# A graph network layer pair whose last step takes 384 nodes instead of 768

### What does this kernel compute?

```python
def _edgeconv(x, src, dst, wa, ba, g, be, rm, rv, wb, bb):
    x_i = x[dst]
    x_j = x[src]
    m = jnp.concatenate([x_i, x_j - x_i], axis=-1)
    m = jax.nn.relu(m @ wa.T + ba)
    m = (m - rm) * (g * jax.lax.rsqrt(rv + BN_EPS)) + be
    m = m @ wb.T + bb
    return jax.ops.segment_sum(m, dst, num_segments=x.shape[0])
...
h = _edgeconv(x, src, dst, w1a, b1a, g1, be1, rm1, rv1, w1b, b1b)
h = jax.nn.relu(h)
h = h / jnp.maximum(jnp.linalg.norm(h, axis=-1, keepdims=True), NORM_EPS)
return _edgeconv(h, src, dst, w2a, b2a, g2, be2, rm2, rv2, w2b, b2b)
...
x = _layernorm(x + _L0_gnn_ref(x, edge_index, ...), axis=-1)
```

### Which lines change?

The last step handles one half, the last 384 nodes, so 224 nodes are computed twice instead of 608. Loads, turns, products, marks and sums of that step take one half; only the two gathers of that half are made; messages keep both halves' width in the later vector operations. The last rows go out in one store instead of two; in the second layer ScalarE normalises two of their tiles and VectorE one, instead of three each. Loops that ran to the last step stop four steps earlier, and those four steps are written out behind them (TensorE and VectorE in the second layer, ScalarE in both; TensorE's last loop of the first layer, of two steps, is written out too).

```diff
-    OVERLAP = STEPS * STEP - N
+    OVERLAP = LAST * STEP + SUB - N
...
+    def last_rows(t):
+
+        return t[N - SUB:N, :].rearrange("(p t) c -> p (t c)", t=TILES)
+
+    def is_last(i):
+
+        return isinstance(i, int) and i == LAST
+
+    def halves(i):
+
+        return range(1 if is_last(i) else HALVES)
...
                 def store_last():
                     sp.wait_ge(L["stored"][1], loads(LAST - 1))
-                    for s, made in enumerate(("out_begun", "out_made")):
-                        sp.wait_ge(L[made], 1 if L.n == 0 and s == 0 else STEPS)
-                        sp.dma_start(rows_of(OUT[L.n], LAST)[:, s, :],
-                                     y_out[:, 0, s * TILES:(s + 1) * TILES, :].rearrange("p t c -> p (t c)")
-                                     ).then_inc(L["stored"][0], 16)
+                    if L.n == 1:
+                        sp.wait_ge(L["out_begun"], STEPS)
+                    sp.wait_ge(L["out_made"], STEPS)
+                    sp.dma_start(last_rows(OUT[L.n]),
+                                 y_out[:, 0, 0:TILES, :].rearrange("p t c -> p (t c)")).then_inc(L["stored"][0], 16)
...
-                    gather(i, i % 2, range(2) if L.n == 1 and i < 2 else range(4))
+                    gather(i, i % 2, (0, 2) if i == LAST else range(2) if L.n == 1 and i < 2 else range(4))
...
                 def turn_nodes(i, slot):
 
                     pe.wait_ge(L["x_loaded"][slot], slot_loads(i, slot))
-                    for s in range(HALVES):
+                    for s in halves(i):
...
-                    over_steps(pe, step, unrolled=4)
+                    over_steps(pe, step, 0, LAST - 4, unrolled=4)
+                    for i in range(LAST - 4, LAST):
+                        step(i, i % 2)
                 node_sums(LAST, 0, 0)
                 edge_sums(LAST, 0, 0)
-                node_sums(LAST, 0, 1)
-                edge_sums(LAST, 0, 1)
...
-                    for t in range(TILES):
+                    for t in range(2):
                         last = nc.scalar.activation(y_out[:, 0, t, :], y_sum[:, 0, t, :], ACT.Identity,
                                                     bias=shift[:, 0, t:t + 1], scale=rinv[:, 0, t:t + 1])
...
-                over_steps(act, step, unrolled=2 + 2 * n)
+                over_steps(act, step, 0, LAST - 4, unrolled=2 + 2 * n)
+                for i in range(LAST - 4, LAST):
+                    step(i, i % 2)
...
-                    for s in range(HALVES):
+                    for s in halves(i):
                         dve.wait_ge(L["xh_made"], i * HALVES + s + 1)
                         V.tensor_tensor(x_part[:, slot, 1, s * SUB:(s + 1) * SUB], ps_x[:, s, 0:SUB],
...
-                    mark(1)
+                    if not is_last(i):
+                        mark(1)
...
-                    over_steps(dve, step, unrolled=4)
+                    over_steps(dve, step, 0, LAST - 4, unrolled=4)
+                    for i in range(LAST - 4, LAST):
+                        step(i, i % 2)
                 if n == 0:
...
                     square_sums(LAST, 0, 0)
-                    square_sums(LAST, 0, 1)
...
-                    residual(LAST, 0, 1)
                     variances(LAST, 0)
```

More of the change, by code:

```diff
@@ L283, in all_stored @@
         def all_stored(eng, L):
-            eng.wait_ge(L["stored"][0], loads(LAST) + 16)
+            eng.wait_ge(L["stored"][0], loads(LAST))
             eng.wait_ge(L["stored"][1], loads(LAST - 1))
@@ L328, in load @@
                     sp.wait_ge(L["xt_ps"], (i - 1) * HALVES)
-                sp.dma_start(x_in[:, slot, :, :], rows_of(IN[L.n], i)).then_inc(L["x_loaded"][slot], 16)
+                if is_last(i):
+                    sp.dma_start(x_in[:, slot, 0, :], last_rows(IN[L.n])).then_inc(L["x_loaded"][slot], 16)
+                else:
+                    sp.dma_start(x_in[:, slot, :, :], rows_of(IN[L.n], i)).then_inc(L["x_loaded"][slot], 16)
             load(layers[0], 0, 0)
@@ L351, in load_residual @@
                         sp.wait_ge(L["z1_added"], i - 1)
-                    sp.dma_start(res_in[:, slot, :, :], rows_of(x, i)).then_inc(L["res_loaded"][slot], 16)
+                    if is_last(i):
+                        sp.dma_start(res_in[:, slot, 0, :], last_rows(x)).then_inc(L["res_loaded"][slot], 16)
+                    else:
+                        sp.dma_start(res_in[:, slot, :, :], rows_of(x, i)).then_inc(L["res_loaded"][slot], 16)
                 def store(i, slot):
@@ L389, in _ @@
                 if L.n == 0:
-                    sp.wait_ge(L["xt_ps"], STEPS * HALVES)
+                    sp.wait_ge(L["xt_ps"], STEPS * HALVES - 1)
                     sp.wait_ge(L["stored"][0], loads(0))
@@ L559, in turn_edges @@
                 def turn_edges(i, slot):
-                    pe.wait_ge(L["rows_gathered"][slot], slot_loads(i, slot) * 4)
-                    for k in range(4):
+                    pe.wait_ge(L["rows_gathered"][slot], slot_loads(i, slot) * 4 - (32 if is_last(i) else 0))
+                    for k in (0, 2) if is_last(i) else range(4):
                         last = nc.tensor.transpose(ps_g[:, k * SLOTS:(k + 1) * SLOTS], gathered[:, slot, k, :], ident[:])
@@ L577, in edge_first_products @@
                     pe.wait_ge(L["gt_made"], i + 1)
-                    pre = ps_e[:, 0:HALVES * SLOTS]
-                    nc.tensor.matmul(pre, wr_t[:, n, :], g_t[:, slot, 0:2 * SLOTS], start=True, stop=False)
-                    nc.tensor.matmul(pre, wd_t[:, n, :], g_t[:, slot, 2 * SLOTS:], start=False,
+                    width = len(halves(i)) * SLOTS
+                    pre = ps_e[:, 0:width]
+                    nc.tensor.matmul(pre, wr_t[:, n, :], g_t[:, slot, 0:width], start=True, stop=False)
+                    nc.tensor.matmul(pre, wd_t[:, n, :], g_t[:, slot, 2 * SLOTS:2 * SLOTS + width], start=False,
                                      stop=True).then_inc(L["pre_ps"], 1)
                 def node_first_products(i, slot):
-                    for s in range(HALVES):
+                    for s in halves(i):
                         pe.wait_ge(L["xh_made"], i * HALVES + s + 1)
@@ L599, in message_products @@
                                      v_rows[:, n:n + 1, :].to_broadcast([128, HALVES, C]), start=True, stop=False)
-                    for s in range(HALVES):
+                    for s in halves(i):
                         last = nc.tensor.matmul(ps_e[:, (2 + s) * C:(3 + s) * C], msg_t[:, slot, s * SLOTS:(s + 1) * SLOTS],
-                                                wp[:, n, :], start=False, stop=(s == HALVES - 1))
+                                                wp[:, n, :], start=False, stop=(s == halves(i)[-1]))
                     last.then_inc(L["mout_ps"], 1)
@@ L611, in node_sums @@
                     elif n == 1:
-                        pe.wait_ge(layers[0]["z_read"][s], STEPS)
+                        pe.wait_ge(layers[0]["z_read"][s], STEPS - s)
                     for t in range(TILES):
@@ L621, in edge_sums @@
                     if s == 0:
-                        pe.wait_ge(L["onehot_made"], i * 2 + 2)
+                        pe.wait_ge(L["onehot_made"], i * 2 + len(halves(i)))
                         pe.wait_ge(L["mout_made"], i + 1)
@@ L690, in _ @@
                     step(LAST - 3, 1)
-                    over_steps(pe, step, LAST - 2)
-                else:
-                    over_steps(pe, step, unrolled=4)
+                    step(LAST - 2, 0)
+                    step(LAST - 1, 1)
+                else:
+                    over_steps(pe, step, 0, LAST - 4, unrolled=4)
+                    for i in range(LAST - 4, LAST):
+                        step(i, i % 2)
                 node_sums(LAST, 0, 0)
                 edge_sums(LAST, 0, 0)
-                node_sums(LAST, 0, 1)
-                edge_sums(LAST, 0, 1)
             with pe.If(takes_general_path(pe)):
@@ L759, in relu_nodes @@
                     act.wait_ge(L["u_ps"], i + 1)
-                    nc.scalar.activation(act_t[:, slot, :].rearrange("p (s c) -> p s c", s=HALVES), ps_u[:, :, 0:SUB],
+                    k = len(halves(i))
+                    nc.scalar.activation(act_t[:, slot, 0:k * SUB].rearrange("p (s c) -> p s c", s=k), ps_u[:, 0:k, 0:SUB],
                                          ACT.Relu, bias=bias).then_inc(L["act_made"], 1)
@@ L827, in _ @@
                     relu_out(LAST, 0, 0)
-                    relu_out(LAST, 0, 1)
                     root_of(LAST, 0)
@@ L1114, in square_sums @@
                                                       1.0, 0.0, ALU.mult, ALU.add, sumsq[:, slot, t:t + 1])
-                    if s == 1:
+                    if s == halves(i)[-1]:
                         last.then_inc(L["stats_made"], 1)
@@ L1141, in variances @@
                     dve.sem_inc(L["sums_begun"], 1)
-                    for t in range(HALVES * TILES):
+                    for t in range(len(halves(i)) * TILES):
```

(5 more changed lines are left out.)

### What did one profiled run look like?

One profiled execution on the slowest core, in us unless ns is written; L12 is line 12 of the kernel. 1 busy time (PEld: TensorE's weight loads), 2 busy tenths in 40 slices (PEclk: granted clock), 3 DMA queues, 4 the chain that ended last, 5 costly groups with the idle time before them and its releaser, 6 DMA issues.

```text
span 1647.8 us, 47081 instructions
## 1 busy us (share of the span) xinstructions
PE 1589.6 (96%) x14502; PEld 1507.1 (91%) x14502; DVE 1490.2 (90%) x6581; ACT 1227.4 (74%) x2885; POOL 1023.9 (62%) x1074
## 2 busy tenths in 40 slices
PE   2899999999999999999979999999999999999997
PEld 2799999999999999999969999999999999999997
DVE  7698989999899998999859999999999999999998
ACT  1566666666666666666648888888888888888887
POOL 2677666766666666666636666666666666666662
PEclk9899999999999999999999999999999999999999
DMA  2565555555555555555537777777777777777775
GB/s 54 179 192 173 177 178 171 178 174 176 170 178 179 177 168 177 172 174 178 177 124 226 240 240 241 243 239 242 242 240 244 238 241 239 244 240 239 242 243 183
DMA packets 215938, 330.92 MB, mean 201 GB/s; under 512 B 30062, under 2 KB 198256, under 8 KB 215879
## 3 DMA queue, kind: packets, MB, share of 16 engines
q1 hardware_dynamic: 181703, 259.50, 47.8%
q0 software_dynamic: 34176, 70.80, 16.6%
HBM read 227.17 MB, written 103.02 MB: 200 GB/s over the span
## 4 chain that ended last, share of the span: by engine, by line
PE 92%; POOL 2%; DVE 2%; DMA 2%; issue 1%; ACT 0%; DVEq 0%; ACTq 0%; POOLq 0%
PE ps_z L616 20%; PE ps_u L590 16%; PE ps_z L626 15%; PE ps_x L571 10%; PE ps_e L579 8%; PE ps_g L563 7%; PE ps_e L601 7%; PE ps_e L580 7%; PE ps_e L598 2%; POOL gathered L468 2%; DMA gathered<-in_x_dram,edge_idx 1%; DVE packed L934 0%; DMA gathered<-h_dram,edge_idx 0%; DVE found L929 0%; DMA win_src_i<-in_src_dram,win_idx 0%
## 5 line engine op out<-in xcount | busy, mean ns | idle before, releaser
L468 POOL DMA_INDIRECT gathered<-in_x_dram,edge_idx x524 | 514.8, 982 | 287.2 <-issue 134.7
L468 POOL DMA_INDIRECT gathered<-h_dram,edge_idx x524 | 495.5, 946 | 304.1 <-PE ps_g L563 159.8
L616 PE MATMUL ps_z<-wp,act_t 128*128 128x128 f32 x3144 | 436.9, 275 | 0.9 <-DVE wp L1060 0.3
L616 PEld LDWEIGHTS ps_z<-wp,act_t 128*128 128x128 f32 x3144 | 392.6, 192 | 1.9 <-ACT act_t L760 1.1
L590 PE MATMUL ps_u<-x_part,wl_part 128*128 128x384 f32 x1572 | 369.1, 370 | 2.7 <-ACT x_part L742 1.8
L626 PE MATMUL ps_z<-msg_part,onehot 128*128 128x128 bf16 x4716 | 349.3, 219 | 2.2 <-DVE msg_part L1106 2.2
L791 ACT ACTIVATE y_out<-y_sum,shift,rinv 128x128 f32<-128x128 f32 x780 | 341.4, 494 | 0.5 <-DVE shift L1182 0.5
L626 PEld LDWEIGHTS ps_z<-msg_part,onehot 128*128 128x128 bf16 x4716 | 308.1, 98 | 9.3 <-DVE onehot L1094 2.5
L590 PEld LDWEIGHTS ps_u<-x_part,wl_part 128*128 128x128 f32 x1572 | 283.4, 190 | 17.2 <-ACT x_part L742 2.1
L1086 DVE TENSOR_TENSOR x_part<-ps_x,x_part 128x384 fp32r<-128x384 f32 x524 | 264.5, 546 | 2.9 <-ACT x_part L742 2.9
L760 ACT ACTIVATE act_t<-ps_u,cols 128x768 f32<-128x768 f32 x262 | 235.2, 898 | 15.8 <-PE ps_u L590 15.8
(11 more groups left out here) (130 smaller groups left out, 2078.7 us busy)
## 6 DMA issues: line engine op xcount, KB each, us to landing
x_in<-in_x_dram SPq DMA_DIRECT2D x131, 384.0 KB
x_in<-h_dram SPq DMA_DIRECT2D x131, 384.0 KB
res_in<-in_x_dram SPq DMA_DIRECT2D x131, 384.0 KB
h_dram<-y_out SPq DMA_DIRECT2D x130, 384.0 KB
out_dram<-y_out SPq DMA_DIRECT2D x130, 384.0 KB, 2.8
gathered<-in_x_dram,edge_idx POOLq DMA_INDIRECT x524
gathered<-h_dram,edge_idx POOLq DMA_INDIRECT x524
all_src_i<-in_src_dram SPq DMA_DIRECT2D x1, 488.3 KB
```

Source lines behind the costliest of these rows:

```text
L468: nc.gpsimd.indirect_dma_start(out=gathered[:, slot, k, :], out_offset=None, in_=table, in_offset=bass.IndirectOffsetOnAxis(ap=edge_idx[:, ...
L616: nc.tensor.matmul(ps_z[0:PN, s, t * C:(t + 1) * C], act_t[:, slot, at:at + PN], wp[:, n, :], start=(t == 0), stop=False)
```

### How fast was the old version?

| what | us |
|---|---|
| median of 3 runs (lowest to highest) | 1650.92 (1649.43 to 1651.5) |
| the profiled execution's own time; its span | 1649.71; 1647.8 |
| TensorE busy in the window 700 to 800; in 1500 to 1600 | 100.00; 100.00 |
| VectorE busy in the same windows | 92.28; 93.98 |
| ScalarE busy in the same windows | 68.05; 88.08 |
| one full step in the chain, by piece: turn of edges, turn of nodes | 0.44, 0.66 |
| ... edge first products (two lines), node first products | 0.49, 0.43, 1.05 |
| ... bias, message products | 0.12, 0.45 |
| ... node sums and edge sums, of each half | 0.67, 0.50 |
| one mark of a half in `onehot` (VectorE, line 1094) | 0.31 |
| wait of TensorE for the first random gather of the second layer | 6.0 |

### Faster or slower?

Run time stayed within half a per cent, down by 0.18%.

The kernel after takes 1648.19 us (median of 22 runs, 1645.83 to 1650.27) against 1650.93 us (22 runs, 1648.75 to 1652.82). The ratio is 0.9982, with a 95% interval of 0.9976 to 0.9988: 3.0 us faster, 2.0 to 4.0.

What follows compares the result with a forecast made beforehand. TensorE was taken as full until each layer's last step, so only earlier last stores count: 2.3 us in the first layer plus 1.5 in the second, 3.8 us, giving 1647.1 us, 8 in 10 between 1645.0 and 1649.8.

Steps and rivals of the forecast that it cites:

- The steady stretches keep their time: Both layers before the last step: the change touches only that step, so the time of the rest stays.
- the first layer's part lets the second layer's gather start 2.1 to 2.4 us earlier: End of first layer: the random gather waits for the last store, so it starts about 2.1 us earlier, to 2.4.
- 1.7 us of earlier work: First layer's end: normalised rows of the last step but one come about 1.7 us earlier, from 1.5 plus about 0.2.
- 0.4 us for a store issue that falls away: First layer's last store: one of its two issues goes, half of 0.82 us.
- the last rows' own squares and normalisation were the later path: First layer's end: if this holds, the gather starts up to 2.4 us earlier instead of about 2.1.
- the second half's mark in `onehot`: First layer's last step: one 0.31 us mark goes, worth about 0.2 us.
- TensorE then restarts 2.1 to 2.4 us earlier too, put at 2.3 us in the sum: Start of second layer: TensorE idles 6.0 us for the gather; the gather's earlier start counts as 2.3 us of gain.
- the second layer's part is about 1.5 us: End of second layer: 1.0 us plus one issue of 0.41 us, about 1.5 us, comes off.
- 0.84 us was forecast: Second layer's last step on VectorE: 0.34 us of waiting plus 0.5 us for one turn gives 0.84 us.
- The last store's first issue: End of second layer: 1.0 us comes off, as ScalarE's six normalisations (2.42 us) stay and the store after them must land first.
- The forecast 0.4 us for one issue less: Second layer's last store: one issue of 0.41 us goes.
- the straight code behind the loops may stall the engines: New loop exits: instruction stalls of 2 to 3 us per layer outweigh the gain, about 1652.5 us; chance of slower 0.06.

### Why was the prediction right, and where it was wrong?

**The outcome.** The forecast was 3.8 us less and 1647.1 us; the median fell by 2.7 us to 1648.19 us, and by the ratio of the runs by 3.0 us (2.0 to 4.0). Direction and range held. The forecast gain is about 1 us above the measured one, but still inside its interval.

**The main cause.** The last step of each layer (step 130) is the one step that nothing hides: its work stands ahead of the last stores. With half of it gone, the stretch from the messages of step 129, the last full step, to TensorE's restart in the second layer fell from 22.99 to 21.33 us, and the stretch from step 129's messages to the end of the kernel from 19.12 to 17.65 us, together 3.1 us. With the half step in the first layer alone only the first stretch fell (20.60 and 19.16 us); in the second layer alone, only the last (22.76 and 17.60 us). Their medians, 1649.88 and 1649.44 us against 1650.65 us, point the same way but do not settle it by themselves: single runs of one kernel spread over 3 to 5 us, and the intervals of both reach no change. So that each layer carries its part is shown by one profile of each kernel, not by the times.

**"The steady stretches keep their time": right.** From TensorE's restart to step 129 of the second layer, the profile of before has 776.76 us and that of after 777.10 us. Ahead of step 129 of the first layer the profile of after is 0.51 us shorter, which cannot be put down to the change: it arises in the first steps, which do the same work in both, and over eight kernels this start spreads by 1.7 us.

**That the first layer's part lets the second layer's gather start 2.1 to 2.4 us earlier: right in size, off in its parts.** It was issued 2.29 us earlier, measured from step 129's messages. The forecast made 2.1 us of this from 1.7 us of earlier work, which were to move the landing of step 129's store, and 0.4 us for a store issue that falls away; 2.4 us were to come if the last rows' own squares and normalisation were the later path. They were. Step 129's normalised rows came only 1.52 us earlier (8.87 against 7.35 us after its messages): the last step's messages came the forecast 1.48 us earlier, but the second half's mark in `onehot`, which goes and was put at 0.2 us, gave only 0.04 us. The issue was not worth 0.4 us as such: with both halves kept and only the two last stores made one, the gather was issued 0.48 us later than before, as the store of 384 KB took 2.39 us from its issue to the next work, and the last one of 192 KB before took 1.95 us. What went is VectorE's work on the second half. The chain of waits of the kernel before ends there, with squares, root and two normalisations:

```profile
839.82 0.20 DVE squares L1113
840.02 0.02 DVE sumsq L1113
...
840.81 1.04 DVE y_out L1169 x2
841.85 0.02 issue
841.86 1.93 DMA h_dram<-y_out
```

With the half step in both layers, the same chain goes through the landing of the store of step 129, for which the last one must wait; this is the path that the 2.1 us were counted on:

```profile
835.77 0.97 DVE y_out L1181
836.74 0.02 issue
836.76 2.38 DMA h_dram<-y_out
839.14 0.02 issue
839.15 1.84 DMA h_dram<-y_out
```

**That TensorE then restarts 2.1 to 2.4 us earlier too, put at 2.3 us in the sum: missed in the profile of after.** This step took the gather's own time as fixed. In that profile, TensorE began 1.66 us earlier, since from the gather's issue to TensorE's first turn it took 7.94 us instead of 7.31 us. That time is not the gather's own: four loads of 384 KB run beside it, and in seven profiles with them it was 6.77 to 7.94 us. With the loads held back until the gather had landed it was 3.87 us. "DMA: Bandwidth & Descriptors" of the Trainium skill, section "Issuing engines are not separate DMA queues", says that DMAs issued from SyncE and from GpSimd run on the same 16 engines and interleave; the fall from 7.94 to 3.87 us agrees. Where exactly the gather falls among the loads in each run is open. With the half step in the first layer alone it took 7.21 us, and the restart came 2.39 us earlier, as forecast. So this term was 1.66 us in one profile and 2.39 us in another of the same first layer, and neither gives its mean. With the loads held back the whole kernel took 1644.86 us, with all five runs shorter than the shortest of the change alone.

**That the second layer's part is about 1.5 us: right.** The message rest of the last step (VectorE's first work on its messages) came 5.10 us after that of step 129, where it was 5.98 us: 0.88 us less, and 0.84 us was forecast. The last store's first issue came 0.98 us earlier after step 129's messages (forecast 1.0), and the end 1.47 us earlier. The forecast 0.4 us for one issue less is again not the issue's: with both halves in one store the stretch was 19.20 us, no shorter than before. That the last store waits for the landing of the one before was tested too: with only the 160 rows stored that the store of step 129 leaves out, and no wait for it, the issue went another 0.96 us earlier. The kernel took 1653.42 us all the same, because that store, from 53 partitions, landed 5.4 us after its issue, in the first layer's end, where the whole half's landed after 1.84 us.

**That the straight code behind the loops may stall the engines, the way named to end slower: it did not.** With only the loop ends written out the written-out steps of the second layer followed each other by 5.98 to 5.99 us, as before, the two stretches were 22.96 and 19.12 us, those of before, and the ratio was 1.0002 (0.9993 to 1.0011).

**What stays open.** The two stretches sum to 3.1 us in one pair of profiles; 2.39 and 1.52 us, the parts of the two one-layer kernels, sum to 3.9 us; the median fell by 2.7 us. These lie in the interval of 2.0 to 4.0 us. Each kernel has one profile, and that of the change is of its second shortest run of 22, that of the half step in the first layer alone of the shortest of 11. So the runs do not say how the 1 us between forecast and median divides among the gather's landing, the return of TensorE's clock and the spread of whole runs.

### What carries over to other kernels?

Cut work in the last step of a pipelined loop, and before any point at which everything is awaited, as nothing hides it there: the two ends became 3.1 us shorter here, for 4.8 us less of TensorE's busy time. It does not count in full, since other engines and the stores share the chain. Price such a cut along that chain, and do not take a DMA's time as fixed where bulk loads are issued beside it: the random gather took 7.9 us beside four loads and 3.9 us without them. Before storing fewer rows, look at how many partitions they come from: 53 partitions landed later than 128, with less than half the bytes.

### What did the runs show that was not expected?

- A store of 79.5 KB from 53 partitions, with one of a single row behind it, took 5.4 us to land, at about 23 GB/s; one of 192 KB from 128 partitions took 1.84 us, at about 400 GB/s. Storing fewer bytes earlier made the kernel slower than before (1653.42 against 1650.46 us). Against the profile of the change alone, its profile lost 5.1 us in the two stretches with the late landings and 2.7 us by a late return of TensorE's clock.
- TensorE's granted clock after the pause between the layers came back to 2.4 GHz 6.0 us after the restart before, 6.2 us after the change, and 10.6, 13.7 and 13.8 us in three of the other kernels (one last store for both halves; the loads held back; the 160 rows stored without the wait), with TensorE busy for 2.00 of 2 us at 1.2 GHz for a while. From the messages of step 0 to those of step 1 it took 5.3 us where the clock came back after 6.0 us, and 8.03 us in the last two. "TensorE: Matmul & The Clock Gate" of the Trainium skill, section "What's actually happening", has the engine at the 1.2 GHz level after idleness and at 2.4 GHz after sustained work, as the windows show it. What decides which of these delays an execution gets is open; in the kernel with the loads behind the gather it took back 2.73 of the 4.07 us that TensorE had gained by its restart.
- Delaying four loads by some 6 us (the first went 18.46 us after step 129's messages instead of 12.59 us), the only edit on top of the change, gave 1644.86 us against 1650.46 us before (ratio 0.9963, 0.9949 to 0.9978), where the change alone has the ratio 0.9982 (0.9976 to 0.9988): about as much again as the change gave, though the two kernels were not run side by side.
